# Feed-forward layer of batches 3 and 4 from unnormalised turned rows with centred factors, the row scale applied behind it

### What does this kernel compute?

```python
def mamba(hidden, z, ...):               # hidden = ctx, z = _layernorm(x)
    x = einsum('bld,ed->bel', hidden, in_proj_w)
    x = silu(causal_conv4(x, conv_w) + conv_b)          # 512 channels
    dt_low, B, C = split(einsum('bdl,ed->bel', x, x_proj_w), [16, 32])
    dt = softplus(einsum('brl,dr->bdl', dt_low, dt_proj_w) + dt_proj_b)
    # for each channel d and each of 16 states n, over time:
    #   state = state * exp(dt * A) + dt * x * B ;  y = sum_n state * C
    y = y + D * x
    return swapaxes(y * silu(z), 1, 2)

def ffn(x, factors, bias):
    return einsum('btd,rde->bte', x, factors) / sqrt(8) + bias

x = x + mamba(ctx, _layernorm(x), ...)   # called x1 below
x = x + ffn(_layernorm(x), factors, bias)
```

### What was edited?

The layer norm is (x1 - mean) * r, with r one number for each row. The layer is linear, so for batches 3 and 4 the rows go into it unnormalised and r is multiplied on behind it; the mean is taken out of the factors (each column's mean over the 512 inputs is subtracted) in place of the rows. What has to be turned is then `x1` itself, a block of 128 columns at a time, as soon as the step of that block has been added: `turn_w` and `w_copy`, in steps 10 to 15. The last block of batch 4 isn't turned back at all: GpSimd adds `yg` of step 15, which is still in channel order, to the turned `x` (`late_column`). Bias comes as a row spread over all partitions, added by GpSimd. The products of batch 3 all stand in steps 13 to 15; those of batch 4 are split by blocks of the contraction, and 6 of the 16 stand in step 15. `bc` and `dt_low` become one tile. Tiles 0 to 7 keep their places.

```diff
+RAW_STATS = {8: ((12, 4), (12, 6), (12, 7)), 9: ((13, 3), (13, 4), (13, 5)),
+             10: ((13, 6), (13, 7), (14, 2)), 11: ((14, 3), (14, 4), (14, 5))}
+RAW_LAYER = {8: (13, 4), 9: (14, -1), 10: (14, 4), 11: (15, -1)}
+RAW_FINAL = {8: (13, 7), 9: (14, 3), 10: (14, 7), 11: (15, 3)}
+RAW_BIAS = {8: (13, 3), 9: (14, 1), 10: (14, 4), 11: (15, 2)}
+W_ORDER = ((2, 0), (2, 1), (2, 2), (3, 3), (2, 3), (3, 0), (3, 1), (3, 2))
+W_STEP = (10, 10, 11, 11, 12, 13, 14, 15)
...
+        z_bank = [work2[:], work1[:], dA[:, 0, 0, :], dA[:, 0, 1, :]]
...
         @block.tensor
...
+            def turn_w(s, w):
+                b, k = w
+                pe.wait_ge(x1_added, s)
...
+                for t in range(KB):
+                    tr = pe.transpose(work0[:, t * P:(t + 1) * P], x1_columns(b, k)[:, t, :], ident[:])
+                tr.then_inc(w_turned, 1)
+            def raw_layer(t):
...
                 for k in range(KB):
+                    mm = pe.matmul(work1[:], rows_T(2, k)[:, t % KB * P:(t % KB + 1) * P], fsum[:, k, :],
+                                   start=(k == 0), stop=(k == KB - 1))
+                mm.then_inc(r_mm, 1)
+            def z_layer(t, ks):
+                for k in ks:
+                    pe.wait_ge(w_evac, W_ORDER.index((3, k)) + 1)
+                    mm = pe.matmul(z_bank[t], rows_T(3, k)[:, t * P:(t + 1) * P], fsum[:, k, :],
+                                   start=(k == 0), stop=(k == KB - 1))
...
+            def factor_mean():                       # at the start of step 4
...
+                for k in range(KB):
+                    mm = pe.matmul(work1[:], mean_w[:], fsum[:, k, :], start=(k == 0), stop=(k == KB - 1))
+                mm.then_inc(f_mean, 1)
...
+                    if s == STEPS - 1 and i == 2:
+                        pe.wait_ge(d_dt, STEPS)
+                        z_layer(0, (0, 1))
+                    if s == STEPS - 1 and i == 4:
+                        pe.wait_ge(r_final, KB)
+                        z_layer(1, (0, 1))
+                    if s == STEPS - 1 and i == 6:
+                        z_layer(0, (2,))
+                        z_layer(1, (2,))
...
-            last_layer(STEPS - KB - 2)
-            turn_xn(STEPS - KB - 1, work2)
+            z_layer(2, (0,))
+            pe.wait_ge(w_evac, len(W_ORDER))
             turn_y(STEPS - 1)
...
-            last_layer(STEPS - KB - 1, last_xnT)
...
-            for i in range(1, KB + 1):
-                if i < KB:
-                    turn_z(i)
-                pe.wait_ge(z_xnT, i)
...
-                for k in range(KB):
-                    pe.matmul(z_ffn_bank[i - 1][:], h[:, i - 1, 1, k * P:(k + 1) * P], fsum[:, k, :],
-                              start=(k == 0), stop=False)
-                pe.matmul(z_ffn_bank[i - 1][:], ones[:], bias_parts[:], start=False, stop=True).then_inc(z_ffn, 1)
+            for t in range(KB):
+                if t == 2:
+                    z_layer(2, (1, 2))
+                if t == 3:
+                    z_layer(3, (0, 1, 2))
+                pe.wait_ge(z_late, t // 2 + 1)
+                z_layer(t, (3,))
...
         @block.scalar
...
+            def w_copy(w):                           # pairs 5 and 7 of steps 10 to 15
+                act.wait_ge(w_turned, W_ORDER.index(w) + 1)
...
+                act.activation(rows_T(*w), work0[:], ACT.Copy).then_inc(w_evac, 1)
...
         @block.vector
...
+            def raw_final(t):
...
+                dve.scalar_tensor_tensor(out=x1_block(2, t % KB), in0=work1[:], scalar=t_r[:, 1, t % KB:t % KB + 1],
+                                         in1=x1_block(2, t % KB), op0=ALU.mult, op1=ALU.add).then_inc(r_final, 1)
...
+            for t in range(KB):
+                dve.wait_ge(z_expv, t + 1)
+                dve.wait_ge(z_bias, t + 1)
+                dve.wait_ge(z_mm, t + 1)
+                dve.scalar_tensor_tensor(out=x1_block(BATCH - 1, t), in0=z_bank[t], scalar=t_r[:, 1, t:t + 1],
+                                         in1=h[:, t, 0, :], op0=ALU.mult, op1=ALU.add).then_inc(z_final, 1)
...
         @block.gpsimd
...
+            def centre(k):                           # pairs 1, 3, 5, 7 of step 5
+                pool.wait_ge(f_mean_evac, 1)
+                pool.tensor_tensor(fsum[:, k, :], fsum[:, k, :], row_b[:], ALU.subtract).then_inc(f_centred, 1)
+            def late_column(half):
+                cols = slice(half * (L // 2), (half + 1) * (L // 2))
+                pool.wait_ge(gated, STEPS)
...
+                pool.tensor_tensor(acc[:, KB - 1, cols], acc[:, KB - 1, cols], yg[:, cols], ALU.add
+                                   ).then_inc(z_late, 1)
+            def raw_bias(t):
...
+                pool.tensor_tensor(x1_block(2, t % KB), x1_block(2, t % KB), row_b[:], ALU.add).then_inc(r_bias, 1)
+            def with_bias(t):
+                pool.wait_ge(x1_added, STEPS)
+                pool.wait_ge(row_landed, 16)
+                pool.tensor_tensor(h[:, t, 0, :], x1_block(BATCH - 1, t), row_b[:], ALU.add).then_inc(z_bias, 1)
```

More of the change, by code:

```diff
@@ L44 @@
 WARM_UP = 32
-SCALE_SLOTS = (0, 2, 4, 6)
+SCALE_SLOTS = (4, 5, 6, 7)
+MEAN, VAR, NORM, TURN, EVAC, LAYER, FINAL = range(7)
+RAW_STATS = {8: ((12, 4), (12, 6), (12, 7)), 9: ((13, 3), (13, 4), (13, 5)),
[5 more added lines that the diff above has]
+W_STEP = (10, 10, 11, 11, 12, 13, 14, 15)
 POLY_BELOW = 2.0 ** -7
@@ L87, in build @@
         c_rep = sb("c_rep", [P, PAIRS, 2, L])
-        bc = sb("bc", [2 * N + BC_ROW, L])
-        dt_low = sb("dt_low", [P, L])
+        dt_low = sb("dt_low", [BC_ROW + 2 * N, L])
+        bc = dt_low
         u = sb("u", [P, 2, KB, L])
@@ L106, in build @@
         xnT = sb("xnT", [P, KB, P])
+        row_b = sb("row_b", [P, DI])
+        mean_w = sb("mean_w", [P, P])
         bias_row = xn
@@ L167, in build @@
             sem(f"t_{n}") for n in ("mean", "var", "lnv", "expv", "nb", "xn", "turned", "xnT", "ffn", "final"))
-        z_bn, z_aggr, z_lnv, z_expv, z_nb, z_xn, z_turned, z_xnT, z_ffn, z_final = (
-            sem(f"z_{n}") for n in ("bn", "aggr", "lnv", "expv", "nb", "xn", "turned", "xnT", "ffn", "final"))
+        z_bn, z_aggr, z_lnv, z_expv, z_bias, z_late, z_mm, z_final = (
+            sem(f"z_{n}") for n in ("bn", "aggr", "lnv", "expv", "bias", "late", "mm", "final"))
+        w_turned = sem("w_turned")
+        w_evac = sem("w_evac")
+        mean_w_ready = sem("mean_w_ready")
+        f_mean = sem("f_mean")
+        f_mean_evac = sem("f_mean_evac")
+        f_centred = sem("f_centred")
+        row_landed = sem("row_landed")
+        r_mm = sem("r_mm")
+        r_bias = sem("r_bias")
+        r_final = sem("r_final")
+        first_stored = sem("first_stored")
         out_stored = sem("out_stored")
@@ L188, in conv_count, with blocks_at, turned_by, w_at @@
             return conv_order.index((n, i)) + 1
+        def blocks_at(part, s, at):
+            early = {t: ((t + KB, 4), (t + KB, 6), (t + KB, 7), (t + KB + 1, 0), (t + KB + 1, 4),
+                         (t + KB + 2, -1), (t + KB + 2, 2)) for t in range(2 * KB)}
+            if part <= NORM:
+                early.update(RAW_STATS)
+            return [t for t, parts in early.items() if parts[part] == (s, at)]
+        def turned_by(s):
+            return sum(at <= s for at in W_STEP)
+        def w_at(s):
+            return [w for w, at in zip(W_ORDER, W_STEP) if at == s]
+        def rows_T(b, k):
+            return x1_block(0, k) if b == 2 else acc[:, k, :]
         def on_pool(p):
@@ L268, in store @@
             def store(b, k):
-                if b < BATCH - 1:
+                if b < BATCH - 2:
                     sp.wait_ge(t_final, b * KB + k + 1)
+                elif b < BATCH - 1:
+                    sp.wait_ge(r_final, k + 1)
                 else:
@@ L273, in store @@
                 sp.dma_start(out[bass.ds(b, 1), k * P:(k + 1) * P, :].rearrange("b p d -> (b p) d"),
-                             x1_block(b, k)).then_inc(out_stored, 16)
+                             x1_block(b, k)).then_inc(first_stored if b == 0 else out_stored, 16)
             spread_bc(0)
@@ L279, in _ @@
                     load_x(b + 2)
+                if b == 2:
+                    sp.wait_ge(f_centred, KB)
+                    sp.dma_start(row_b[:], bias.to_broadcast([P, DI])).then_inc(row_landed, 16)
                 if b >= 2:
@@ L297, in _ @@
                 store(BATCH - 1, k)
-            sp.wait_ge(out_stored, STEPS * 16)
+            sp.wait_ge(first_stored, KB * 16)
+            sp.wait_ge(out_stored, (STEPS - KB) * 16)
         @block.tensor
@@ L322, in dt_proj @@
                     pe.wait_ge(d_dt, n)
[L323 removed]
+                pe.matmul(dt_bank(n)[:], w_dt[0:BC_ROW, n % KB * P:(n % KB + 1) * P], dt_low[0:BC_ROW, :], start=True, stop=True
                           ).then_inc(d_mm, 1)
@@ L331, in turn_y, with turn_xn @@
                 tr.then_inc(y_turned, 1)
-            def turn_xn(t, bank=work1):
+            def turn_xn(t):
```

(152 more changed lines are left out.)

17 lines of the change are left out of this document (removed).

### What does the profiler show before the change?

The page is one execution under the profiler, slowest core; times in us unless marked ns, Lnnn a source line. Parts: engine busy times, 40 slices in busy tenths (PEclk is TensorE's granted clock), DMA queues, the critical chain, the costliest instruction groups (busy, mean ns, idle before and its releaser), DMA issues.

```text
span 534.4 us, 3951 instructions
## 1 busy us (share of the span) xinstructions
PE 424.5 (79%) x988; PEld 179.8 (34%) x1000; DVE 484.1 (91%) x390; ACT 349.0 (65%) x607; POOL 438.7 (82%) x219
## 2 busy tenths in 40 slices
PE   8625967786855958898888897889888879788997
PEld 4202322332322323333333343324333333333443
DVE  5688999999999999989999999989999999999542
ACT  2578463876539876598678875697679757555240
POOL 1037999999998899979999799979999999999100
PEclk9885979799879889899899899899898989899899
DMA  5989445444984000010591000000790000000012
GB/s 173 272 250 383 163 78 118 79 82 82 282 306 118 0 0 0 1 59 2 188 412 73 0 20 1 8 14 0 264 389 21 0 20 1 21 0 20 0 41 79
DMA packets 20287, 53.69 MB, mean 100 GB/s; under 512 B 2708, under 2 KB 2708, under 8 KB 20264
## 3 DMA queue, kind: packets, MB, share of 16 engines
q1 hardware_dynamic: 16296, 45.05, 23.8%
q0 software_dynamic: 3968, 8.39, 8.7%
HBM read 48.98 MB, written 4.46 MB: 100 GB/s over the span
## 4 chain that ended last, share of the span: by engine, by line
POOL 38%; DVE 19%; issue 18%; PE 17%; ACT 4%; DMA 3%; SPq 1%; POOLq 0%; DVEq 0%; ACTq 0%
POOL h L850 26%; DVE dA L719 10%; POOL h L843 9%; PE y L356 6%; PE work L349 4%; DVE h L719 3%; DVE h L725 3%; PE work L437 2%; DMA b_rep<-bc_scratch 2%; PE work L316 2%; POOL dtu L836 2%; ACT dA L552 1%; DVE acc L667 1%; PE work L351 1%; POOL fsum L861 1%
## 5 line engine op out<-in xcount | busy, mean ns | idle before, releaser
L850 POOL TENSOR_TENSOR h<-b_rep,dtu 128x1024 f32<-128x1024 f32 x127 | 305.2, 2479 | 10.9 <-DMA b_rep<-bc_scratch 10.6
L356 PE MATMUL y<-h,ident 128*128 128x512 f32 x512 | 260.3, 647 | 59.8 <-DVE h L725 54.3
L552 ACT ACTIVATE dA<-dt,a_neg 128x512 f32<-128x512 f32 x256 | 165.9, 680 | 111.1 <-DVE h L725 84.7
L719 DVE TENSOR_TENSOR_SCAN dA<-dA,h 128x1024 f32<-128x1024 f32 x80 | 182.8, 2285 | 2.8 <-POOL h L850 2.5
L356 PEld LDWEIGHTS y<-h,ident 128*128 128x128 f32 x512 | 100.5, 205 | 206.5 <-issue 108.8
L843 POOL TENSOR_TENSOR h<-h,c_rep 128x1024 f32<-128x1024 f32 x48 | 119.4, 2487 | 20.2 <-DVE h L719 20.2
L719 DVE TENSOR_TENSOR_SCAN h<-dA,h 128x1024 f32<-128x1024 f32 x48 | 109.5, 2281 | 9.6 <-ACT dA L552 9.1
L725 DVE TENSOR_TENSOR h<-dA,c_rep 128x1024 f32<-128x1024 f32 x80 | 97.3, 1216 | 1.1 <-DVE dA L719 0.2
L308 PE MATMUL work<-ctx_sb,w_in 128*128 128x512 f32 x60 | 33.1, 684 | 17.6 <-DVE x L739 16.0
L349 PE MATMUL work<-fsum,xnT 128*128 128x512 f32 x88 | 41.0, 609 | 0.0
L667 DVE SCALAR_TENSOR_TENSOR acc<-work,chan,acc 128x511 f32<-128x511 f32 (+2 forms) x45 | 32.3, 729 | 0.2
(11 more groups left out here) (111 smaller groups left out, 360.7 us busy)
## 6 DMA issues: line engine op xcount, KB each, us to landing
b_rep<-bc_scratch SPq DMA_DIRECT2D x32, 512.0 KB, 8.7
c_rep<-bc_scratch SPq DMA_DIRECT2D x32, 512.0 KB, 8.2
fsum<-factors POOLq DMA_DIRECT2D x8, 1024.0 KB, 9.3
x<-x SPq DMA_DIRECT2D x4, 1024.0 KB, 8.1
out<-x SPq DMA_DIRECT2D x16, 256.0 KB, 2.0
ctx_sb<-ctxT SPq DMA_DIRECT2D x3, 512.0 KB, 6.0
ctx_sb<-ctxT SPq DMA_DIRECT2D x2, 256.0 KB, 4.2
w_in<-w_inT SPq DMA_DIRECT2D x2, 256.0 KB, 4.5
```

The costliest lines, as they stand in the source:

```text
L356: mm = pe.matmul(y[:], ident[:], h[:, (s * PAIRS + j) % H_RING, i, :], start=False, stop=(j == SUM_ORDER[-1] and i == 1))
L552: act.activation(dA[:, j % 2, i, :], dt[:, k % 2, :], ACT.Exp, scale=a_neg[:, k, 2 * j + i:2 * j + i + 1]).then_inc(exp_done, 1)
L719: dve.tensor_tensor_scan(pair if j in POOL_C else decay, decay, pair, 0.0, ALU.mult, ALU.add).then_inc(scanned, 1)
L850: pool.tensor_tensor(h[:, (s * PAIRS + j) % H_RING], b_rep[:, j], dtu[:, k % 2, :].unsqueeze(1).to_broadcast([P, 2, L]), ALU.mult).then_in ...
```

### What were the times without the change?

| | before |
|---|---|
| median of 3 runs | 535.95 us (534.97 to 536.77) |
| the profiled execution: its time | 536.2 us |
| the profiled execution: span | 534.4 us |
| busy: VectorE (DVE) | 484.1 us, 91% |
| busy: GpSimd (POOL) | 438.7 us, 82% |
| busy: TensorE (PE) | 424.5 us, 79% |
| busy: ScalarE (ACT) | 349.0 us, 65% |
| granted TensorE clock, 450 to 480 us / 500 us to the end | 0.94 / 1.00 |

### What did the forecast say?

The prediction took TensorE to bound the kernel behind the last step, with VectorE and GpSimd full in the steps; 18.4 - 2.8 - 1.5 - 1.5 = 12.6 us saved gave about 523 us, between 518.5 and 528.5.

### Did it help?

Change in run time: -2.3%.

The kernel after takes 523.98 us (median of 4 runs, 521.48 to 526.43); the kernel before took 536.11 us beside it (4 runs, 534.97 to 536.77). The ratio is 0.9768, 95% interval 0.9745 to 0.979.

What follows compares the result with a forecast made beforehand.

Steps and rivals of the forecast that it cites:

- The end behind the last step: Behind the last step, six TensorE layers give way to ten single products of 0.86 us each, taking 18.4 us out.
- VectorE, full in the steps, pays for its four additions: In the steps, VectorE gets four additions of 0.7 us each, 2.8 us, all paid.
- GpSimd's bias additions hide behind its lead and VectorE's delay: In steps 13 to 15, GpSimd's four bias additions, 5.2 us, hide behind its 4.4 us lead and VectorE's delay.
- Late work of TensorE: In steps 13 to 15, TensorE fills to about 25 of 27 us; late sums free the product ring late, costing 1.5 us.
- Centring the factors in step 5: In step 5, GpSimd's four subtractions, 5.2 us against a few us of idle time, cost 1.5 us.
- the stretch between the last product with C and the gate: From the last product with C to the gate of `y`: left at 2.1 us, with no cost put down.
- The rival case: Filled TensorE holds up GpSimd and VectorE in its loaded steps; 30 us paid against 18.4, about 547 us; chance of slower 0.03.

### Why was the prediction right, and which of its terms missed?

The forecast was 523 us, between 518.5 and 528.5; 523.98 us were measured.

- **The end behind the last step is the main cause of the gain, and it was sized right.** The prediction had the stretch from the gate of `y` (VectorE's product that ends the last step) to the end at 12.6 us, made of single products, the last addition and a store. Measured were 12.96 us, against 30.97 before. What was changed for batch 4 carries it, as far as was tried: with batch 3 alone done the new way the same stretch still took 28.88 us, and the kernel 541.68 us, 0.9% slower than before. That batch 3's two layers left the end brought only 2.1 us of it by itself, since they had filled TensorE's wait for batch 4's norm. Without them TensorE was busy 2.38 of 7.50 us, its clock stood at 0.61 over the layer that followed, and that layer took 6.11 us; the next, at full clock, took 3.44. The Trainium skill (TensorE: Matmul & The Clock Gate, "What's actually happening") says that the throttled state is the default one and activity releases it. This stretch of the trace agrees: the clock was low behind the wait and full again behind the layer's 6.11 us of work.
- **VectorE, full in the steps, pays for its four additions (2.8 us): confirmed in the traces.** It is busy 2.43 us longer there. With GpSimd's additions of bias left out the steps from 13 on took 89.21 us, and with VectorE's additions cut to 64 of 512 columns as well 87.13; VectorE had no wait in either, so the 2.08 us are its own work. The times of four runs each don't show these 2 us (524.41 and 524.04 us). The Trainium skill (Perfetto Trace Analysis, "Identifying the Most-Contended Engine") calls the engine with the highest occupancy the most contended; VectorE, at 92%, is that engine here, and the trace agrees.
- **GpSimd's bias additions hide behind its lead and VectorE's delay: right, though the chain of waits seemed to say otherwise, and without the delay about 1 us of them shows.** The chain runs along GpSimd for 46% of the span. Yet with these 5.1 us left out the kernel took 524.41 us, and the steps from 13 on 89.21. They took 89.01 in a kernel that kept the additions and only moved batch 4's early products behind the last step. In three executions with the additions, where VectorE had no wait in step 13, TensorE waited 0.79 to 2.05 us for GpSimd's last product with C; in two of them the gate came about 1.0 us later behind the last product (4.77 and 4.78 us in place of 3.74), and the third has less work of TensorE there.
- **Late work of TensorE costs 1.5 us: the kind right, the place and the size not.** The prediction filled TensorE to about 25 of 27 us a step and had the cost come through the ring of buffers for the products with C, which late sums free late. TensorE was busy 79.85 of 91.31 us, and the cost came as one wait of VectorE for the layer of tile 8, 2.18 us. It hangs on where a stretch of low clock falls: with 0.50 in 9 us ahead of that layer VectorE waited 3.46 us, with 0.62 2.18 us, with 0.81 or 1.00 not at all. The kernel with the early products moved is the same program up to step 15, and there the wait is missing.
- **Centring the factors in step 5 costs 1.5 us: wrong.** GpSimd ended that step 4.05 us late and the next one 0.75 us, about as late as it had begun (0.92). Its idle time in two steps took all 5.2 us. So it is in all seven traces with the new code: steps 5 and 6 together took 58.96 to 59.49 us, 59.66 before.
- **Mis-sized: the stretch between the last product with C and the gate.** The prediction left it at 2.1 us; it is 3.74 us, since two products of batch 4 stand between the last two sums. With all six early products moved behind the last step it was 2.63 us, but the end was 4.79 us longer. Having them early is worth 2.7 to 3.7 us in the traces and 2.0 us by the ratios of the times, whose intervals overlap (527.19 us measured).

In sum the steps and the gate paid 0.73 + 4.43 + 1.65 = 6.8 us where 5.8 had been put down, and the end brought 18.0 where 18.4 had been. That the sum of the costs is so close is in part luck: 1.5 us for the centring that cost nothing stand against a gate 1.65 us later that had no term, and the wait of 2.18 us was missing in other executions of the same code. The 0.73 us by which step 13 begins later are of one trace; in six other kernels it began 1.9 to 3.8 us later than before, and what makes that difference stays open. The rival case, in which TensorE's 17 us and all 13 us of the other two engines are paid (547 us), did not come about. The run-to-run spread of 5 us in the kernel after is larger than any single cost named here; only the traces' stretches tell them apart, by one execution each. The 18 us of the end are well clear of it.

### What carries over to other kernels?

Work behind the last step is best cut by letting a linear layer start before its row statistics exist, with scale and mean applied to rows and weights afterwards. Merely taking other work out of that stretch can leave TensorE waiting and its clock low, as the 28.88 us with batch 3 alone show. To find who pays in a full stretch, add up the busiest engine's own busy time and its waits. A chain of waits can follow another full engine whose work costs little, and a cut that gains may have gained by a wait that happened not to occur: look for a second execution of the same code before you credit the cut.

### What did the runs show of the hardware that had not been expected?

TensorE's clock falls in the middle of the steps although TensorE is busy for most of the time: 0.62 over 437 to 446 us, after 9 us in which it was busy 7.02 us at 1.00. Just before, it had waited 1.98 us for VectorE. The same wait of 1.98 us, in the same code, was followed by a clock of 1.00 in two other executions and by 0.81 over the same window in three, in one of them after 9 us in which TensorE was busy throughout (428 to 437 us). With batch 3 alone the wait was 3.10 us, and 0.50 stood over 439 to 448 us. So where a product stands in the program doesn't fix the clock at which it runs. A layer that VectorE doesn't wait for in one execution can hold it up by 2.18 us in the next:

```profile
437.00:446.00 9.00, 7.08 (x18) 2.82 (x19) 8.97 (x7) 5.61 (x12) 8.92 (x6) 1.00 0.00 0
```

```profile
439.00:448.00 9.00, 8.14 (x9) 2.85 (x10) 8.93 (x6) 5.71 (x12) 8.92 (x6) 0.50 0.00 0
```

The first of these lines is of the kernel without the additions of bias and with VectorE's cut to 64 columns, the second of the kernel with batch 3 alone the new way.
